# Attention with the next pair's projection matmuls weighted towards one step of each unit

## What was changed

The table that deals out the pieces gets weights. In each unit of the running pair, the step three after the unit's first (the one whose value matmuls are the first of the unit) counts as four shares, and every other step as one. The pieces are then dealt evenly over the shares. Their order is as it was, and nothing else differs. For a pair of 64 steps, 56 pieces fall on 74 shares where they fell on 62 steps.

```diff
@@ def qkv_fill():
     for p in range(NPAIR - 1):
         lo, hi = U_FIRST[4 * p], U_LAST[4 * p + 3] + 1
         pieces = [(p + 1, kind, b, k) for kind, b in QKV_UNITS for k in range(4)]
+        ends = [U_FIRST[4 * p + qc] + 3 for qc in range(4)]
+        shares = [i for i in range(lo, hi - 2) for _ in range(4 if i in ends else 1)]
         for n, piece in enumerate(pieces):
-            table[lo + int((hi - lo - 2) * n / len(pieces))].append(piece)
+            table[shares[n * len(shares) // len(pieces)]].append(piece)
     return table
```

## What the kernel has to compute

```python
qkv = (x @ Wqkv + bqkv).reshape(B, L, 3, n_heads, head_dim)   # 16 heads of 64
scores = jnp.einsum('bqhd,bkhd->bhqk', q, k) / math.sqrt(head_dim)
scores = scores + slopes * (-|pos_q - pos_k|)                 # ALiBi
probs = softmax(scores)
out = jnp.einsum('bhqk,bkhd->bqhd', probs, v).reshape(B, L, D)
return out @ Wout + bout
```

## Where the time went without the edit

| | before |
|---|---|
| median of 3 runs | 2863.89 us (2851.44 to 3091.29) |
| profiled execution | 2853.56 us |
| its span, slowest core (all cores) | 2852.0 us (2822.6 to 2852.0) |
| PE busy | 2624.9 us, 92% |
| DVE busy | 1280.4 us, 45% |
| ACT busy | 873.5 us, 31% |
| L1403 PE, first value matmul of each step, x456 | idle ahead of it 45.2 us, of which 35.1 us ended by DVE stB L1449 |
| L1414 ACT exp, x456 | 469.4 us busy, mean 1029 ns |
| L1435 DVE ALiBi product, x456 | 349.0 us busy, mean 778 ns |

### Its profile

The page is one execution under the profiler, slowest core; times in us unless marked ns, Lnnn a source line. Parts: engine busy times, 40 slices in busy tenths (PEclk is TensorE's granted clock), DMA queues, the critical chain, the costliest instruction groups (busy, mean ns, idle before and its releaser), DMA issues.

```text
span 2852.0 us, 36923 instructions; the slowest of 8 cores (2822.6 to 2852.0 us)
## 1 busy us (share of the span) xinstructions
PE 2624.9 (92%) x13414; PEld 1111.8 (39%) x13414; DVE 1280.4 (45%) x1781; ACT 873.5 (31%) x1073; POOL 193.9 (7%) x189
## 2 busy tenths in 40 slices
PE   2899988999999998999999999989999999978999
PEld 1455544444444443434444444443222222224331
DVE  5455557322132221313233333385777777768002
ACT  2455541201101001010100000024677777852660
POOL 0000000000000000000000000002211121113000
PEclk9999998999999999999999999999999999998995
DMA  7111133688888898897860100021222111027002
GB/s 167 16 20 20 20 63 119 115 155 159 162 154 170 156 153 164 145 173 153 160 189 30 60 30 0 1 89 55 56 56 56 52 56 41 16 43 135 1 1 118
DMA packets 56206, 251.61 MB, mean 88 GB/s; under 512 B 15762, under 2 KB 21026, under 8 KB 45026
## 3 DMA queue, kind: packets, MB, share of 16 engines
q0 software_dynamic: 20128, 156.30, 31.9%
q1 hardware_dynamic: 35186, 92.87, 9.5%
q10 hardware_dynamic: 720, 0.09, 0.0%
HBM read 375.90 MB, written 29.62 MB: 142 GB/s over the span
## 4 chain that ended last, share of the span: by engine, by line
PE 66%; DMA 15%; DVE 9%; issue 4%; DVEq 3%; ACT 3%; SPq 0%; POOL 0%; ACTq 0%; POOLq 0%
DMA wout<-w_outT 8%; PE pR L1095 7%; PE pY L1095 6%; PE pG L1095 6%; DMA weT<-wev 5%; PE pY L1187 5%; PE pR L1187 5%; PE pG L1187 5%; PE pR L628 4%; PE pS L1345 3%; PE pY L1403 3%; PE pT L1345 3%; PE pY L1405 3%; PE pR L634 2%; ACT eS L1414 2%
## 5 line engine op out<-in xcount | busy, mean ns | idle before, releaser
L1435 DVE TENSOR_TENSOR eS<-eS,toep 128x1024 bf16<-128x1024 bf16 x456 | 349.0, 778 | 140.3 <-ACT eS L1414 139.4
L1095 PE MATMUL pY<-wout,win 128*128 128x512 bf16 x1376 | 319.3, 386 | 18.2 <-DVE wev L1172 12.4
L1095 PE MATMUL pR<-wout,win 128*128 128x512 bf16 x1360 | 310.7, 382 | 15.7 <-DVE wev L1172 10.3
L1095 PE MATMUL pG<-wout,win 128*128 128x512 bf16 x1360 | 310.7, 382 | 15.1 <-DVE wev L1172 10.3
L1414 ACT ACTIVATE eS<-pR 128x1024 bf16<-128x1024 f32 x228 | 234.7, 1029 | 83.5 <-PE pR L1386 83.2
L1414 ACT ACTIVATE eS<-pG 128x1024 bf16<-128x1024 f32 x228 | 234.7, 1029 | 62.9 <-PE pG L1386 62.2
L1403 PE MATMUL pY<-eS,vt 128*65 128x512 bf16 x456 | 177.0, 388 | 45.2 <-DVE stB L1449 35.1
L1095 PEld LDWEIGHTS pY<-wout,win 128*128 128x128 bf16 x1376 | 135.9, 99 | 188.1 <-issue 33.0
L1095 PEld LDWEIGHTS pR<-wout,win 128*128 128x128 bf16 x1360 | 133.1, 98 | 181.2 <-issue 25.3
L1095 PEld LDWEIGHTS pG<-wout,win 128*128 128x128 bf16 x1360 | 133.4, 98 | 179.2 <-issue 22.3
L628 PE MATMUL pR<-lnT,ipw 128*128 128x512 bf16 x768 | 185.4, 387 | 0.5 <-ACT xraw L665 0.3
(11 more groups left out here) (232 smaller groups left out, 3079.9 us busy)
## 6 DMA issues: line engine op xcount, KB each, us to landing
win<-w_in POOLq DMA_DIRECT2D x32, 2048.0 KB, 16.9
wout<-w_outT POOLq DMA_DIRECT2D x32, 2048.0 KB, 27.3
weT<-wev SPq DMA_DIRECT2D x64, 256.0 KB, 6.7
weTs<-weT SPq DMA_DIRECT2D x8, 2048.0 KB, 8.5
toep<-toep SPq DMA_DIRECT2D x8, 1984.0 KB, 9.6
xs<-x SPq DMA_DIRECT2D x16, 512.0 KB, 5.2
xres<-x SPq DMA_DIRECT2D x4, 2048.0 KB, 19.4
invb<-inv SPq DMA_DIRECT2D x64, 128.0 KB, 2.9
```

Of the source, the lines that this page charges most:

```text
L1095: ins = pe.matmul(acc[v % 3][:, nh * 512:(nh + 1) * 512], win[c % 2][:, a, dt * 128:(dt + 1) * 128], wout[c % 2][:, a, nh * 512:(nh + 1) * ...
L1435: dve.tensor_tensor(es, es, toep[:, p % 2, :, off:off + 512], ALU.mult).then_inc(sc_al, 1)
```

## Measured

New time over old: 0.9949, so faster.

The changed kernel takes 2845.51 us (median of 13 runs) where the kernel before takes 2860.48 us (median of 13 runs beside it). The ratio is 0.9949, with a 95% interval of 0.9930 to 0.9967. On 2860 us that is 14.6 us less, between 9.4 and 20.0 us. Some runs of both kernels were disturbed (one half of the chip at a lower clock); the ratio leaves them out.

A forecast was written before the change was run, and what follows sets the result against it. TensorE was taken to set the attention's pace while pieces are dealt. From undisturbed times of about 2851 to 2864 us, 27 times about 0.82 us, or 22 us, came off: 2835 us, 8 chances in 10 of 2822 to 2854 us.

The forecast's parts named there:

- The main cause: At each unit's change, pieces done while TensorE waits for VectorE's copy of pY: about 22 us less.
- 27 times 0.82 us: Waits at unit changes in the stretch with pieces: two more pieces in each, 0.82 us apiece, about 22 us in all.
- the sum: The forecast's total over the unit changes: 27 times about 0.82 us, or 22 us, bounded by 26.2 us of waits.
- The copy's end doesn't move: At a unit's change, VectorE's copy of pY ends when it did, so the first value matmul starts where it did.
- Steps without a piece cost nothing at ScalarE: Steps losing their piece fall to 0.88 us, below one exp (1.03 us), but two score tiles cover that; small losses.
- The wait itself: TensorE's wait for the copy of pY before first value matmuls: 27 times, 0.97 us each, 26.2 us in all.
- the filling: Two more pieces of about 0.41 us, 0.82 us of work, done inside each wait at a unit's change.
- The way to slower: TensorE's clock granted 0.92 over the denser stretch of about 540 us: some 45 us back, kernel near 2880 us.

## Review

### Why the prediction was right in direction and range, and half again too high in size

**The main cause, as forecast.** The change was forecast to bring 22 us by putting projection work of the next pair into the time in which TensorE waits, at each change of a unit, for VectorE to copy pY out. It brought 14.6 us (ratio 0.9949, interval 0.9930 to 0.9967), and this is where they come from. The idle time ahead of the first value matmul of units 1 to 27 fell from 31.2 to 13.1 us, and the seven pairs with pieces from 525.3 to 507.6 us, 17.7 us less. With the same burst of pieces put in the middle of each unit the kernel was slower than before (ratio 1.0038). With the copies cut from 512 to 32 columns in both kernels, only 2.2 of the 17.7 us in the pairs were left. The 17.7 us of the pairs and the 14.6 us of the whole kernel differ by less than the interval.

**The step that was too large: 27 times 0.82 us.** The prediction gave every one of the 27 waits two more pieces of 0.41 us. It was not for want of pieces: by the kernel's table the marked steps (those that hold these waits) have 92 pieces where they had 28. But the idle time fell by 18.1 us instead of 22.1 us, in four groups:

- The first five waits had only 0.5 to 0.6 us of idle time, since the short pairs already held two pieces at that step: 2.8 us gained where the sum put 4.1 us. The mean wait of 0.97 us hid that they differ. What is put in beyond the wait brings nothing.
- In the last units of the four pairs of 64 steps (units 15, 19, 23 and 27) the marked step held no piece before, and of its three pieces now two are transposes of 128 columns. Such a piece takes about 0.11 us, a projection piece 0.43 us. The idle time fell from 1.9 to 1.4 us each, 1.9 us in all where the sum put 3.3 us. With the transposes moved to the end of the list it fell to 0.15 us each and those pairs took another 1.1 us less.
- In the second units of these pairs (units 13, 17, 21 and 25) the weighted table also takes the piece out of the second step, just ahead of the wait. On the mean of the four, TensorE comes to the marked step 0.38 us earlier and the copy 0.01 us earlier, so that piece's time is only moved into the wait: 2.0 us gained where the sum put 3.3 us. With one piece kept in each of those steps these waits fell from between 0.38 and 0.76 us to between 0.27 and 0.47 us, and pairs 3 to 6 took 0.7 to 1.0 us less each (their transposes stand otherwise too).
- The other 14 waits gained 11.4 us, 0.81 us each, as the sum had it.

**"The copy's end doesn't move" held in part.** The copy needs two things: TensorE's last value matmul of the old unit, and VectorE past the ALiBi product of the new unit's second step. In units 1 to 5 the copy always started as soon as TensorE's matmul allowed, and where pieces left the steps ahead (units 1, 2, 3 and 5) the copy came 0.43 to 1.07 us earlier with it. In unit 17 it started 4.12 us after the first scores before and 4.09 us now, because the two conditions changed places: before, VectorE waited 0.42 us for TensorE; now TensorE is earlier and VectorE is the late one. Over units 13, 17, 21 and 25 and eight cores, 26 of 32 copies started as soon as TensorE's matmul allowed (within 0.03 us) in the kernel before, none with the change, and 16 with the piece kept. And in the seven units from 8 to 26 whose marked step TensorE reaches at the same time as before, the copy starts 0.0 to 0.27 us later, 0.16 us on the mean. Ahead of every late copy of units 13, 17, 21 and 25 VectorE had lost over 0.1 us to stretched ALiBi products. Those that overlap GpSimd's second normalising multiplication last 1.45 us on the mean, and none of the others over 0.70 us. That is read from the traces; no run without GpSimd's work tested it.

**"Steps without a piece cost nothing at ScalarE" held.** Steps without a piece still take 0.87 us, and the idle time of TensorE outside the waits for the copy is 6.6 us before and 6.5 us after (37.8 less 31.2, and 19.6 less 13.1). The level of these two depends by some microseconds on which distances between matmuls are taken as free of waits, the difference between the kernels by less than 1 us.

**The wait itself was read too small.** The profile's 26.2 us count from the modelled end of the matmul ahead, 0.38 us after its start, while the next one could start after 0.216 us. From start times it is 31.2 us. It did no harm here, since the filling was the smaller bound. The Trainium skill, in TensorE: Matmul & The Clock Gate, Back-to-back issue gap, gives 2.5 ns more than one cycle per column at 2.4 GHz for the gap of a single matmul. The traces agree: 0.216 us at 512 columns and 0.056 us at 128. The same section's 131 ns per matmul of 512 columns in a sustained stream is seen nowhere in these traces: the shortest distance of two such matmuls is 0.215 us.

**The way to slower did not come.** A lower granted clock in the denser stretch would have made the kernel slower than before. Two pairs in the windows view (length, PE, PEld, DVE, ACT and POOL busy, granted clock, DMA share, GB/s), first of the kernel before:

```profile
2143.50:2225.50 82.00, 77.25 (x369) 24.20 (x369) 60.53 (x91) 64.14 (x65) 13.69 (x10) 1.00 0.19 51
2225.50:2307.50 82.00, 77.33 (x371) 24.27 (x370) 62.03 (x90) 64.38 (x65) 13.24 (x10) 1.00 0.18 49
```

then of the kernel after:

```profile
2143.00:2222.70 79.70, 77.50 (x371) 24.16 (x370) 61.84 (x90) 63.36 (x65) 13.96 (x10) 1.00 0.20 53
2222.70:2302.60 79.90, 77.79 (x369) 24.01 (x368) 63.42 (x91) 63.33 (x65) 11.52 (x10) 1.00 0.17 50
```

The same work stands in 2.1 to 2.3 us less, at full clock (2.4 GHz) both times.

### What to carry to other kernels

Work of an engine that sets the pace is worth its full time when it is moved from among busy steps into a wait for another engine, up to the length of that wait. When it is moved there from the steps just ahead of the wait, look at what starts the other engine's work: where that is the pacing engine's own last instruction, the wait moves with it (the copies of units 1, 2, 3 and 5 came 0.43 to 1.07 us earlier); where the other engine is busy until then, nothing is won (units 13, 17, 21 and 25: TensorE 0.38 us earlier, the copy 0.01 us). Size such a move wait by wait: take the smaller of the idle time of that very wait and the work that really lands in it, by the columns of its matmuls and not by the count of pieces; 27 waits of mean 0.97 us were waits of 0.5 to 1.9 us. The Trainium skill, in Perfetto Trace Analysis, Matmuls, advises that independent matmul groups rotate through different PSUM banks so that the evacuation of one overlaps the matmuls of the next; with one pY only, the traces show 31.2 us of waits for the copy, and work placed in the wait got back 18.1 us of it without a second tile.

### What the runs showed that I had not expected

VectorE's ALiBi product, 128 partitions by 1024 columns, took at most 0.70 us, unless GpSimd's second normalising multiplication ran beside it: then it took up to 1.80 us. The page shows only the mean of both (778 ns before, 785 ns after). So, as far as the traces show, an engine that is busy 7% of the span has a say, at some changes of a unit, in when VectorE can copy, and with that in how long TensorE waits. The order of the pieces matters as well: with projection pieces in place of transposes TensorE reached the marked step of a pair's last unit 0.64 us later, and the copy started only 0.03 us later (3.67 and 3.70 us after the unit's first scores). The copies' cost is mostly per column: two copies of 512 columns hold VectorE 1.28 us together, two of 32 columns 0.29 us.
